# A one-core FFN with layer norm on Trainium2: squares regrouped in SBUF by GpSimd, and h taken ahead of the scaling on VectorE

## The chip, the core and the metric

One core of one Trainium2 chip runs the whole kernel. The metric is the device time of one execution in microseconds. TensorE, VectorE, ScalarE, GpSimd and the DMA queues (most of them issued by SyncE, SP in the profile) work side by side, ordered by semaphores alone.

## What is computed

For each of B = 128 batches, x[b] is a 128x1024 matrix (C x T). A subject index picks one of 8 weight matrices and a bias:

```python
h = einsum('bct,bcd->bdt', x, weights[subjects]) + bias[subjects][:, :, None]
xn = (h - mean(h)) * rsqrt(var(h) + 1e-5) * ln_weight + ln_bias     # over t
out = x + (einsum('bsk,ok->bso', xn, sign(weight)) * max|weight|) * gamma + beta
```

All in float32. The large product is 128 x 1024 x 1024 per batch.

## The kernel before

**Per batch.** x[b] is loaded with c in the partitions, centred by ScalarE (`xc`, with the mean from an accumulated sum), and projected by TensorE with the subject's weights into `h_ps` (`project`, 16 matmul records per batch at L378). VectorE adds the bias and writes `h` (`take_h`, L512). ScalarE multiplies by the layer norm's weight in eight pieces (`hw`, L324), rounds to `hi` (L309), and squares `h` (`sq`, L315). VectorE subtracts to get `lo` = hw - hi (`low_part`, L530). TensorE multiplies hi and lo by the transposed signs, accumulating 32 matmuls of 512 columns in one half of `big_ps` (`large_product`, L410). VectorE scales the product by `rstd` and the output gain (`scale_product`, L491, frees the PSUM half), adds x (`add_x`, L501, into `ys`), and SP stores it. The rows of the output shift are added to x ahead of time (`shift_x`, L520) or, for the first 16 batches, to the stored output by a late GpSimd DMA (`shift_late`).

**The variance.** `h` stands in SBUF with t (within a block of 128) in the partitions and (block, d) along the columns. The norm is over t, so the mean square of each d is a sum over partitions and blocks, and it is wanted with d in the partitions. So `sum_partitions(b)` reduces `sq` with a transposing reduction to `sq_turn` (128x32, L536), waits for it, reduces it to `sq_group` (128x4, L541), and SP's `regroup_squares(b)` writes this to DRAM (`sq_dram`), waits, and reads it back in four small DMAs into `sq_own` (128x5, with epsilon in the fifth column). `variance(b)` sums it (L549), and GpSimd's `inverse_deviation(b)` raises it to the power -0.5 (`rstd`, 128x1, L728).

**Order of the work.** Every engine's order is written out by hand. TensorE runs project(i+1), then large_product(i). h_ps has one buffer: project(i+1) waits until h of batch i is taken. big_ps has two halves: large_product(i) waits for hi(i), lo(i) and for the scaling of batch i-2. VectorE's window i is scale_product(i-1), take_h(i+1), add_x(i-1), shift_x or other early work, variance(i), low_part(i+1), sum_partitions(i+1). The first batches are written out ahead of the windows. There, before window 2, VectorE does sum_partitions(0), take_h(2), sum_partitions(1), make_gain, variance(0), low_part(2), scale_product(0), add_x(0), variance(1), sum_partitions(2). `make_gain` waits for the maxima of the weights, which SP broadcasts through DRAM (`w_max_dram`, L242). ScalarE's window i is the centring of batch i+2, then hw, hi and sq of batch i+1. SP's `turn_around(b)` is store(b), load(b+8) and regroup_squares(b+2), in this order, in one queue. The last batch's product is cut into parts of 512, 256 and 256 columns (L422), each scaled and added at once (L694, L698).

Of the kernel before, what the change touches and what calls it, by code (L numbers as in the profile page):

```python
# [39 lines left out]
P = 128  # L40
# [14 lines left out]
def adaln_ffn(nc, x, subject, bias, cond_w, weight, gamma, beta, ln_w, ln_b, out):  # L55
# [4 lines left out]
    with ctx:  # L60
# [41 lines left out]
        sq_group = sb("sq_group", [P, NQ])  # L102
        sq_own = sb("sq_own", [P, NQ + 1])
        var_eps = sb("var_eps", [P, 1])
# [17 lines left out]
        sq_dram = nc.dram_tensor("sq_dram", (NQ, Q, NQ), f32).ap()  # L122
# [55 lines left out]
        sq_grouped = sem("sq_grouped")  # L178
        sq_put = sem("sq_put")
        own_free = sem("own_free")  # L180
        sq_got = sem("sq_got")
# [15 lines left out]
        def _(sp):  # L197
# [8 lines left out]

            def regroup_squares(b, first=False):

                sp.wait_ge(sq_grouped, b + 1)
                sp.dma_start(sq_dram.rearrange("g d q -> (g d) q"), sq_group[:]).then_inc(sq_put, 16)  # L210
                if not first:
                    sp.wait_ge(var_done, b)
                    sp.sem_inc(own_free, 1)
                sp.wait_ge(sq_put, 16 * (b + 1))
                for q in range(NQ):
                    sp.dma_start(sq_own[q * Q:(q + 1) * Q, 0:NQ], sq_dram[:, :, q].rearrange("g d -> d g"),
                                 allow_slow_non_contiguous=True).then_inc(sq_got, 16)
# [26 lines left out]
            load(4, 4)  # L244
            sp.wait_ge(eps_made, 1)
            regroup_squares(0, first=True)
            load(5, 5)
            sp.wait_ge(sq_got, 16 * NQ)
            regroup_squares(1)
            load(6, 6)  # L250
            load(7, 7)

            def turn_around(b, slot):
                store(b, slot % 2)
                load(b + UNROLL, slot)
                regroup_squares(b + 2)
# [13 lines left out]
            for b in range(B - UNROLL, B - 1):  # L270
                store(b, b % 2)
                if b + 2 < B:
                    regroup_squares(b + 2)
# [211 lines left out]
        def _(dve):  # L485
            def scale_product(b, u):
# [3 lines left out]
                dve.wait_ge(rstd_done, b + 1)  # L490
                nc.vector.scalar_tensor_tensor(scaled[:], big_ps[:, par, :], rstd[:, par:par + 1],  # L491
# [41 lines left out]
            def sum_partitions(b, first=False):  # L533

                dve.wait_ge(squared, b + 1)
                nc.vector.tensor_reduce(sq_turn[:], sq[:].rearrange("p (n d) -> p n d", d=Q),  # L536
# [228 lines left out]
```

## Time and profile before

| what | value |
|---|---|
| median of 3 runs | 1201.15 us (1200.79 to 1203.09) |
| the profiled execution | 1203.75 us, its span 1201.9 us |
| TensorE busy | 98% of the span |
| TensorE weight loads | 1010.6 us, 84% |
| VectorE | 958.2 us, 80% |
| ScalarE | 884.6 us, 74% |
| GpSimd | 116.2 us, 10% |
| mean granted TensorE clock | 0.995 |
| DMA | 150.27 MB in 135662 packets, 97882 of them under 512 B |

The span is the time from the first to the last instruction of the profiled execution; some 1.9 us of its time lie outside. Shares of busy time are means over the whole span. In the list of costliest groups, each row is a line, an engine, an operation and its tiles, with its busy time, the mean of one, and what ended the idle time before it. In the timeline, neighbouring instructions of one group are merged, so a row's duration is from the start of the first to the end of the last; a bracket gives idle time before it and its releaser.

### The profile page before, as it was taken

Reading aid. Unit: us, or ns where it says so; the run is one execution under the profiler, and the core shown is the slowest. Engines: PE = TensorE matmul, PEld = TensorE weight load, DVE = VectorE, ACT = ScalarE, POOL = GpSimd, SP = SyncE. Lnnn points to the kernel's source line nnn. Section 1 sums busy time; section 2 is a strip of 40 time slices with the busy share of each in tenths; the row PEclk is TensorE's granted clock in tenths of the full one; section 3 lists DMA queues with packets and bytes.
Section 4 is the critical chain, followed back from the end, with each engine's and each line's share of the span. In section 5 each row is a group of like instructions: output and inputs, shape, how many; then the busy total and the mean of one; then the engine's idle time right before and its main releaser. Section 6 shows DMA issues by size and latency. Waiting matters only on the chain.

```text
span 1201.9 us, 20793 instructions
## 1 busy us (share of the span) xinstructions
PE 1183.0 (98%) x6252; PEld 1010.6 (84%) x6254; DVE 958.2 (80%) x1057; ACT 884.6 (74%) x1793; POOL 116.2 (10%) x154
## 2 busy tenths in 40 slices
PE   8799999999999999999999999999999999999998
PEld 5688888888888888888888888888888888888887
DVE  7588778878878778877887878788788788788886
ACT  7577777777777777777777777787777777777773
POOL 1010000111010111101110101100000000000011
PEclk9899999999999999999999999999999999999999
DMA  7343443454444454435444444443433433443412
GB/s 280 110 139 107 130 133 105 135 146 123 123 140 123 123 139 134 128 111 141 136 123 123 142 121 123 135 128 106 131 113 105 132 114 105 123 122 105 123 53 71
DMA packets 135662, 150.27 MB, mean 125 GB/s; under 512 B 97882, under 2 KB 99291, under 8 KB 135644
## 3 DMA queue, kind: packets, MB, share of 16 engines
q1 hardware_dynamic: 132296, 141.69, 38.4%
q0 software_dynamic: 2304, 8.39, 4.3%
q10 hardware_dynamic: 1044, 0.01, 0.1%
q14 instruction: 13, 0.11, 0.0%
q8 instruction: 5, 0.08, 0.0%
HBM read 74.26 MB, written 75.76 MB: 125 GB/s over the span
## 4 chain that ended last, share of the span: by engine, by line
issue 87%; POOL 9%; PE 1%; DMA 1%; DVE 1%; ACT 0%; POOLq 0%; SPq 0%; DVEq 0%
POOL rstd L728 8%; POOL out L735 1%; DMA sq_dram<-sq_group 0%; PE idle_ps L443 0%; PE h_ps L378 0%; PE h_ps L449 0%; PE big_ps L436 0%; DVE h L512 0%; ACT hw L324 0%; ACT hi L309 0%; DMA sq_own<-sq_dram 0%; POOL hw L714 0%; POOLq L727 0%; PE big_ps L410 0%; DMA ys<-in_fside_8xS 0%
## 5 line engine op out<-in xcount | busy, mean ns | idle before, releaser
L410 PE MATMUL big_ps<-signT,hi 128*128 128x512 f32 x2032 | 641.9, 396 | 10.5 <-DVE scaled L491 5.8
L410 PE MATMUL big_ps<-signT,lo 128*128 128x512 f32 x2032 | 631.0, 391 | 0.0
L324 ACT ACTIVATE hw<-h,lnw_t 128x128 f32<-128x128 f32 x1016 | 311.7, 389 | 281.9 <-DVE h L512 281.9
L410 PEld LDWEIGHTS big_ps<-signT,lo 128*128 128x128 f32 x2032 | 382.9, 188 | 81.7
L410 PEld LDWEIGHTS big_ps<-signT,hi 128*128 128x128 f32 x2032 | 373.9, 189 | 83.4 <-issue 11.3
L378 PEld LDWEIGHTS h_ps<-subj_w,xc 128*128 128x128 f32 x2048 | 248.2, 191 | 10.1 <-issue 0.3
L378 PE MATMUL h_ps<-subj_w,xc 128*128 x2048 | 249.2, 275 | 0.0
L530 DVE TENSOR_TENSOR lo<-hw,hi 128x1024 fp32r<-128x1024 f32 x127 | 155.7, 1226 | 97.9 <-ACT hi L309 97.8
L728 POOL TENSOR_TENSOR rstd<-var_eps,neg_half 128x1 f32<-128x1 f32 x128 | 97.5, 762 | 1064.0 <-DVE var_eps L549 1064.0
L512 DVE TENSOR_TENSOR h<-h_ps,bias_dev 128x1024 f32<-128x1024 f32 x128 | 156.2, 1220 | 28.3 <-PE h_ps L378 22.0
L491 DVE SCALAR_TENSOR_TENSOR scaled<-big_ps,rstd,out_gain 128x1024 f32<-128x1024 f32 x127 | 162.1, 1276 | 5.2 <-issue 4.5
L536 DVE TRANSPOSE_TENSOR_REDUCE sq_turn<-sq 128x32 f32<-128x1024 f32 x128 | 158.4, 1238 | 0.0
L309 ACT ACTIVATE hi<-hw 128x1024 fp32r<-128x1024 f32 x128 | 135.7, 1060 | 4.9 <-POOL hw L714 0.9
L315 ACT ACTIVATE sq<-h 128x1024 f32<-128x1024 f32 x128 | 133.6, 1044 | 1.5 <-DVE sq_turn L536 1.5
L549 DVE TENSOR_REDUCE var_eps<-sq_own 128x1 f32<-128x5 f32 x128 | 20.0, 156 | 87.3 <-DMA sq_own<-sq_dram 85.5
L501 DVE TENSOR_TENSOR ys<-scaled,first_xs 128x1024 f32<-128x1024 f32 x64 | 77.8, 1216 | 0.0
L501 DVE TENSOR_TENSOR ys<-scaled,w_rows 128x1024 f32<-128x1024 f32 x63 | 76.6, 1216 | 0.0
L301 ACT ACTIVATE xc<-first_xs,x_mean_neg 128x1024 f32<-128x1024 f32 x64 | 73.6, 1150 | 3.2
L301 ACT ACTIVATE xc<-w_rows,x_mean_neg 128x1024 f32<-128x1024 f32 x64 | 73.6, 1150 | 2.1
L520 DVE TENSOR_TENSOR first_xs<-first_xs,out_shift 128x1024 f32<-128x1024 f32 x56 | 68.2, 1219 | 0.0
L520 DVE TENSOR_TENSOR w_rows<-w_rows,out_shift 128x1024 f32<-128x1024 f32 x56 | 68.2, 1218 | 0.0
L293 ACT ACTIVATE x_copy<-first_xs 128x1024 f32<-128x1024 f32 x64 | 66.7, 1042 | 1.9 <-DMA first_xs<-in_x 1.9
(54 smaller groups left out, 261.6 us busy)
## 6 DMA issues: line engine op xcount, KB each, us to landing
out<-ys SPq DMA_DIRECT2D x127, 512.0 KB, 2.9
first_xs<-in_x SPq DMA_DIRECT2D x64, 512.0 KB, 4.0
w_rows<-in_x SPq DMA_DIRECT2D x64, 512.0 KB, 4.1
sq_own<-sq_dram SPq DMA_DIRECT2D x512, 0.5 KB, 2.1
out<-out_shift POOLq DMA_DIRECT2D x16, 512.0 KB, 6.8
w_rows<-in_L_ffn_weight SPq DMA_DIRECT2D x8, 512.0 KB, 9.3
sq_dram<-sq_group SPq DMA_DIRECT2D x128, 2.0 KB, 1.4
subj_w<-in_L_cond_weights SPq DMA_DIRECT2D x1, 512.0 KB, 8.1
```

What stands on the lines that cost most here:

```text
L301: nc.scalar.activation(xc[:, par, :], xs(u), ACT.Identity, bias=x_mean_neg[:, par:par + 1]).then_inc(centred, 1)
L309: nc.scalar.activation(hi[:, par, :], hw[:, par, :], ACT.Copy).then_inc(hi_done, 1)
L324: last = nc.scalar.activation(hw[:, par, k * P:(k + 1) * P], h[:, par, k * P:(k + 1) * P], ACT.Copy, scale=lnw_t[:, k:k + 1])
L378: last = nc.tensor.matmul(h_ps[:, k * P:(k + 1) * P], xc[:, par, k * P:(k + 1) * P], subj_w[:, bass.ds(s, 1), :].rearrange("c a d -> c (a ...
L410: return nc.tensor.matmul(big_ps[:, par, o:o + HALF], part[:, par, k * P:(k + 1) * P], signT[:, k, o:o + HALF], start=(k == 0 and part is hi),
L491: nc.vector.scalar_tensor_tensor(scaled[:], big_ps[:, par, :], rstd[:, par:par + 1], out_gain[:], ALU.mult, ALU.mult).then_inc(big_read, 1)
L501: nc.vector.tensor_tensor(ys[:, u % 2, :], scaled[:], xs(u), ALU.add)\
L512: nc.vector.tensor_tensor(h[:, par, :].rearrange("p (k d) -> p k d", k=K), h_ps[:].rearrange("p (k d) -> p k d", k=K), bias_dev[:, bass.ds ...
L520: nc.vector.tensor_tensor(xs(u), xs(u), out_shift[:], ALU.add).then_inc(shifted, 1)
L530: nc.vector.tensor_tensor(lo[:, par, :], hw[:, par, :], hi[:, par, :].bitcast(f32), ALU.subtract).then_inc(lo_done, 1)
L536: nc.vector.tensor_reduce(sq_turn[:], sq[:].rearrange("p (n d) -> p n d", d=Q), AX.X, ALU.add, apply_transpose=True).then_inc(sq_turned, 1)
L728: nc.gpsimd.tensor_tensor(rstd[:, par:par + 1], var_eps[:], neg_half[:], ALU.pow).then_inc(rstd_done, 1)
```

## The change

The squares no longer go through DRAM. `sum_partitions` stops at `sq_turn`. GpSimd's `gather_squares(b)` copies its four groups of 32 partitions next to each other into `sq_side` (32 x 4 x 33, epsilon in the last column), `variance(b)` reduces this to `var_side` (32x4), and `inverse_deviation(b)` takes the power of all four columns in `rstd_side` and copies each to its 32 partitions of `rstd`. On GpSimd the gather of batch b+1 comes behind the power of batch b. SP's `regroup_squares` is gone from its queue, and x of batches 4 to 7 is loaded without anything in between. On VectorE a window now begins with take_h(i+1), then scale_product(i-1), variance(i), add_x(i-1), the early work or shift, low_part(i+1), sum_partitions(i+1). The scaling waits also for the x-addition of the batch before. Window 2 is replaced by an order written out: variance(0) stands ahead of sum_partitions(1), and take_h(3), low_part(3), dot_with_lnb(0) and scale_product(1) are placed one by one.

```diff
--- sync
-            def regroup_squares(b, first=False):
-                sp.wait_ge(sq_grouped, b + 1)
-                sp.dma_start(sq_dram.rearrange("g d q -> (g d) q"), sq_group[:]).then_inc(sq_put, 16)
-                if not first:
-                    sp.wait_ge(var_done, b)
-                    sp.sem_inc(own_free, 1)
-                sp.wait_ge(sq_put, 16 * (b + 1))
-                for q in range(NQ):
-                    sp.dma_start(sq_own[q * Q:(q + 1) * Q, 0:NQ], sq_dram[:, :, q].rearrange("g d -> d g"),
-                                 allow_slow_non_contiguous=True).then_inc(sq_got, 16)
...
-            load(4, 4)
-            sp.wait_ge(eps_made, 1)
-            regroup_squares(0, first=True)
-            load(5, 5)
-            sp.wait_ge(sq_got, 16 * NQ)
-            regroup_squares(1)
-            load(6, 6)
-            load(7, 7)
+            for b in range(FIRST_SLOTS, UNROLL):
+                load(b, b)
             def turn_around(b, slot):
                 store(b, slot % 2)
                 load(b + UNROLL, slot)
-                regroup_squares(b + 2)
--- vector
+            def scale_product(b, u, first=False):
                 dve.wait_ge(big_done, b + 1)
                 dve.wait_ge(rstd_done, b + 1)
+                if not first:
+                    dve.wait_ge(y_done, b)
...
             def sum_partitions(b, first=False):
                 dve.wait_ge(squared, b + 1)
+                if not first:
+                    dve.wait_ge(sq_gathered, b)
                 nc.vector.tensor_reduce(sq_turn[:], sq[:].rearrange("p (n d) -> p n d", d=Q),
                                         AX.X, ALU.add, apply_transpose=True).then_inc(sq_turned, 1)
-                dve.wait_ge(sq_turned, b + 1)
-                if not first:
-                    dve.wait_ge(sq_put, 16 * b)
-                nc.vector.tensor_reduce(sq_group[:], sq_turn[:].rearrange("p (k q) -> p q k", k=K),
-                                        AX.X, ALU.add).then_inc(sq_grouped, 1)
             def variance(b, first=False):
-                dve.wait_ge(sq_got, 16 * NQ * (b + 1))
-                if not first:
-                    dve.wait_ge(rstd_done, b)
-                nc.vector.tensor_reduce(var_eps[:], sq_own[:], AX.X, ALU.add).then_inc(var_done, 1)
+                dve.wait_ge(sq_gathered, b + 1)
+                if first:
+                    dve.wait_ge(eps_made, 1)
+                else:
+                    dve.wait_ge(rstd_side_done, b)
+                nc.vector.tensor_reduce(var_side[:], sq_side[:], AX.X, ALU.add).then_inc(var_done, 1)
...
             sum_partitions(0, first=True)
             take_h(2, 2, True)
-            dve.wait_ge(sq_grouped, 1)
+            variance(0, first=True)
             sum_partitions(1)
             make_gain()
-            variance(0, first=True)
             low_part(2, 0, True)
-            scale_product(0, 0)
+            scale_product(0, 0, first=True)
+            take_h(3, 3, True)
+            variance(1)
             add_x(0, 0, None, False)
-            variance(1)
             sum_partitions(2)
+            low_part(3, 1, True)
+            dot_with_lnb(0)
+            scale_product(1, 1)
+            variance(2)
+            add_x(1, 1, None, False)
+            sum_partitions(3)
             def window(i, u, stores, late, between):
+                take_h(i + 1, u + 1, True)
                 scale_product(i - 1, u - 1)
-                take_h(i + 1, u + 1, True)
+                variance(i)
                 add_x(i - 1, u - 1, stores, late)
                 between(i + 1, u + 1)
-                variance(i)
                 low_part(i + 1, (u + 1) % 2, True)
                 sum_partitions(i + 1)
-            for i in range(2, LATE + 1):
-                window(i, i, (i - 1) // 2 if i >= 3 else None, False, early_work)
+            for i in range(3, LATE + 1):
+                window(i, i, (i - 1) // 2, False, early_work)
...
             for i in range(B - UNROLL + 1, B):
-                scale_product(i - 1, i - 1)
                 if i + 1 < B:
                     take_h(i + 1, i + 1, True)
+                scale_product(i - 1, i - 1)
+                variance(i)
                 add_x(i - 1, i - 1, (i - 1) // 2, True)
-                variance(i)
--- gpsimd
-            nc.gpsimd.memset(sq_own[:, NQ:], EPS).then_inc(eps_made, 1)
+            nc.gpsimd.memset(sq_side[:, :, T // Q:], EPS).then_inc(eps_made, 1)
+            def gather_squares(b, first=False):
+                pool.wait_ge(sq_turned, b + 1)
+                if not first:
+                    pool.wait_ge(var_done, b)
+                for g in range(NQ):
+                    last = nc.gpsimd.tensor_copy(
+                        sq_side[:, :, g * K:(g + 1) * K].rearrange("d q k -> d k q"),
+                        sq_turn[g * Q:(g + 1) * Q, :].rearrange("d (k q) -> d k q", k=K))
+                last.then_inc(sq_gathered, 1)
             def inverse_deviation(b, par, steady):
                 pool.wait_ge(var_done, b + 1)
+                if b:
+                    pool.wait_ge(rstd_done, b)
+                nc.gpsimd.tensor_tensor(rstd_side[:], var_side[:], neg_half[0:Q, :].broadcast_to([Q, NQ]),
+                                        ALU.pow).then_inc(rstd_side_done, 1)
+                pool.wait_ge(rstd_side_done, b + 1)
                 if steady:
                     pool.wait_ge(big_read, b - 1)
-                nc.gpsimd.tensor_tensor(rstd[:, par:par + 1], var_eps[:], neg_half[:],
-                                        ALU.pow).then_inc(rstd_done, 1)
+                for q in range(NQ):
+                    last = nc.gpsimd.tensor_copy(rstd[q * Q:(q + 1) * Q, par:par + 1], rstd_side[:, q:q + 1])
+                last.then_inc(rstd_done, 1)
...
+            gather_squares(0, first=True)
             for b in range(B):
                 inverse_deviation(b, b % 2, b >= 2)
+                if b + 1 < B:
+                    gather_squares(b + 1)
                 n, rest = divmod(b - (LATE + 3), APART)
```

## Rows read from the trace of the kernel before

**Rows 1.** The page, part 1: busy us, share of the span, number of instructions.
```profile
PE 1183.0 (98%) x6252; PEld 1010.6 (84%) x6254; DVE 958.2 (80%) x1057; ACT 884.6 (74%) x1793; POOL 116.2 (10%) x154
```

**Rows 2.** Timeline of TensorE (start us, us, what): projections of batches 5, 58, 127.
```profile
70.71 1.95 PE L378 MATMUL h_ps<-subj_w,xc 128*128 x16
...
551.60 1.95 PE L378 MATMUL h_ps<-subj_w,xc 128*128 x16
...
1180.61 1.95 PE L378 MATMUL h_ps<-subj_w,xc 128*128 x16
```

**Rows 3.** Timeline of all engines in the start, 32 to 54 us.
```profile
33.84 0.21 DVE L541 TENSOR_REDUCE sq_group<-sq_turn 128x4 f32<-128x32 f32 x1
...
34.36 0.33 SPq L242 DMA_DIRECT2D w_rows<-w_max_dram  x1
...
34.69 1.23 DVE L512 TENSOR_TENSOR h<-h_ps,bias_dev 128x1024 f32<-128x1024 f32 x1 [0.64 <-issue]
...
38.43 1.06 ACT L309 ACTIVATE hi<-hw 128x1024 fp32r<-128x1024 f32 x1
...
39.84 1.39 PE L378 MATMUL h_ps<-subj_w,xc 128*128 x11
...
43.70 0.16 DVE L549 TENSOR_REDUCE var_eps<-sq_own 128x1 f32<-128x5 f32 x1 [2.19 <-DMA sq_own<-sq_dram]
43.81 1.22 DVE L530 TENSOR_TENSOR lo<-hw,hi 128x1024 fp32r<-128x1024 f32 x1
43.94 1.50 POOL L728 TENSOR_TENSOR rstd<-var_eps,neg_half 128x1 f32<-128x1 f32 x1 [23.15 <-DVE var_eps L549]
45.56 1.28 DVE L491 SCALAR_TENSOR_TENSOR scaled<-big_ps,rstd,out_gain 128x1024 f32<-128x1024 f32 x1 [0.53 <-POOL rstd L728]
...
53.16 1.23 DVE L512 TENSOR_TENSOR h<-h_ps,bias_dev 128x1024 f32<-128x1024 f32 x1 [0.53 <-issue]
```

**Rows 4.** Timeline of TensorE in the start: large products of batches 2, 3 and 4.
```profile
46.98 1.19 PE L410 MATMUL big_ps<-signT,hi 128*128 128x512 f32 x2 [5.76 <-DVE scaled L491]
...
61.74 0.70 PE L410 MATMUL big_ps<-signT,hi 128*128 128x512 f32 x2 [2.91 <-issue]
...
72.42 0.71 PE L410 MATMUL big_ps<-signT,hi 128*128 128x512 f32 x2
```

**Rows 5.** Busy time by stretch: PE, PEld, DVE, ACT, POOL, granted clock, DMA share, GB/s.
```profile
45.00:55.00 10.00, 8.02 (x24) 6.44 (x25) 7.09 (x9) 0.58 (x2) 1.00 (x2) 0.66 0.53 160
...
62.00:66.00 4.00, 4.00 (x12) 3.10 (x12) 3.96 (x5) 0.61 (x3) 0.05 (x1) 0.58 0.29 110
...
600.00:800.00 200.00, 198.60 (x1044) 170.11 (x1044) 160.20 (x176) 149.57 (x306) 21.21 (x27) 1.00 0.46 126
```

**Rows 6.** Timeline of all engines around a gap of TensorE in the middle.
```profile
662.73 0.16 DVE L549 TENSOR_REDUCE var_eps<-sq_own 128x1 f32<-128x5 f32 x1 [3.08 <-DMA sq_own<-sq_dram]
...
664.14 0.70 PE L410 MATMUL big_ps<-signT,hi 128*128 128x512 f32 x2 [0.88 <-issue]
```

**Rows 7.** Waits over the whole span: us in total, times, longest us.
```profile
DVE var_eps L549 <- DMA sq_own<-sq_dram: 85.5, 78, 4.0
```

**Rows 8.** Timeline of the end: TensorE's parts, the first scaling, the last addition.
```profile
1193.08 0.39 PE L422 MATMUL big_ps<-signT,lo 128*128 128x512 f32 x1
...
1196.33 0.75 DVE L694 SCALAR_TENSOR_TENSOR scaled<-big_ps,rstd,out_gain 128x512 f32<-128x512 f32 x1 [0.66 <-POOL rstd L728]
...
1197.02 0.28 PE L422 MATMUL idle_ps<-signT,lo 128*128 128x256 f32 x1
...
1199.09 0.42 DVE L698 TENSOR_TENSOR ys<-scaled,w_rows 128x256 f32<-128x256 f32 x1
```

**Rows 9.** GpSimd's small instructions: a group of the lines view, and line L728 (ns).
```profile
L707 POOL TENSOR_SCALAR_AFFINE_SELECT ident<-ident 128x128 bf16<-128x128 bf16 x1 | 0.3, 295 | 0.2 <-POOL ident L705 0.2
...
L728 POOL TENSOR_TENSOR rstd<-var_eps,neg_half x128: 549/550/1612, 43.9 to 1195.7; 128x1 f32<-128x1 f32 x128
```

**Rows 10.** Transfers into w_rows issued from 30 to 50 us, by the tile's view.
```profile
DMA to landing us min/median/max: 3.5/3.7/5.5
```

More of the change, by code:

```diff
@@ L101, in adaln_ffn @@
         sq_turn = sb("sq_turn", [P, T // Q])
-        sq_group = sb("sq_group", [P, NQ])
-        sq_own = sb("sq_own", [P, NQ + 1])
-        var_eps = sb("var_eps", [P, 1])
+        sq_side = sb("sq_side", [Q, NQ, T // Q + 1])
+        var_side = sb("var_side", [Q, NQ])
+        rstd_side = sb("rstd_side", [Q, NQ])
         w_max_wide = sb("w_max_wide", [P, Q])
@@ L121, in adaln_ffn @@
         lnb_dram = nc.dram_tensor("lnb_dram", (K, NQ, Q), f32).ap()
-        sq_dram = nc.dram_tensor("sq_dram", (NQ, Q, NQ), f32).ap()
         big_ps = ps("big_ps", [P, 2, T])
@@ L177, in adaln_ffn @@
         sq_turned = sem("sq_turned")
[L178 to L181, printed above, removed]
+        sq_gathered = sem("sq_gathered")
+        rstd_side_done = sem("rstd_side_done")
         var_done = sem("var_done")
@@ L271, in _ @@
                 store(b, b % 2)
-                if b + 2 < B:
-                    regroup_squares(b + 2)
             for n, (o, width) in enumerate(LAST_PARTS):
@@ L485, in _ @@
         def _(dve):
-            def scale_product(b, u):
+            def scale_product(b, u, first=False):
                 par = u % 2
@@ L688, in _ @@
             dve.wait_ge(rstd_done, B)
+            dve.wait_ge(y_done, B - 1)
             dve.wait_ge(shifted, B - LATE)
```

## The prediction, made before the changed kernel was run

> **What bounds the kernel now.** I read the page's busy times first. TensorE is busy for 1183.0 of 1201.9 us [rows 1], so almost the only time to be had is TensorE's idle time, and time in which it ran at its lower clock. Next I asked the timeline for the starts of the 16 projection matmuls of each batch, because they mark TensorE's period. From batch 5 (70.71) to batch 127 (1180.61) there are 122 periods in 1109.90 us. An undisturbed stretch, batch 5 to batch 58, takes 480.89 us for 53, which is 9.0734 us each [rows 2]. 122 of these would be 1106.95 us, so **2.95 us** were lost in the middle. Ahead of batch 5 the loss is larger. Projection 3 ends at 41.23 [rows 3], and then TensorE sits idle for 5.76 us before the large product of batch 2, and for 2.91 us before that of batch 3 [rows 4]. Over the ten microseconds around the first restart the granted clock is 0.66 [rows 5], which means the 1.2 GHz level for 6.8 us of them.
>
> What ends the gaps is read from VectorE. In the start its order is: partition sum and grouping of batch 0's squares (33.84), h of batch 2 (34.69), the same sum and grouping for batch 1 (the grouping waits for a DMA), the gain, variance 0 at 43.70 (2.19 us idle for another DMA), lo of batch 2 at 43.81, scaling 0, after 0.53 us for its rstd, from 45.56 to 46.84 [rows 3]. TensorE's batch 2 starts 0.14 us later, because it writes the PSUM half which that scaling frees. hi of batch 2 was there at 39.49 [rows 3], so the DMA round trip is what is late. The second gap is its echo: h of batch 3 is taken only at 53.16, 11.9 us after its projection ended [rows 3], and what is made from it comes too late for TensorE, which starts that product at 61.74 [rows 4]. In the middle a variance wait of 3.08 us pushes the lo behind it to 662.8, and TensorE idles 0.88 us until 664.14 [rows 6]. All variance waits on DMAs add up to 85.5 us [rows 7], nearly all of them covered by TensorE. At the end the same wait holds variance 127 and with it rstd, so that the first part is scaled at 1196.33, though TensorE's last matmul of that part started at 1193.08 and ended at 1193.47 [rows 8].
>
> **The change part by part.** *DMAs and grouping.* Per batch five small DMAs, three waits in SP's queue and one reduction of 0.21 us on VectorE [rows 3] go. SP then only stores and loads, and x of batches 5 to 7 is asked for some microseconds earlier. This is worth nothing by itself. VectorE's variance has the same form with 33 columns in place of 5 on 32 partitions. I price it at the same 0.16 us.
>
> *GpSimd's new work.* Per batch: four copies of 32x32, a power on 32x4 in place of 128x1, and four copies of 32x1. No row shows a copy on GpSimd. The nearest are the selection over 128x128 at 0.295 us, which bounds a small copy from above if cost follows size, and the power at 0.55 us undisturbed [rows 9]. I take 0.2 us for a copy, since it is nearer to the selection in kind, with 0.1 and 0.55 us as the ends. Both are above nothing, as the copies didn't exist. The power may take up to 4 x 0.55 = 2.2 us if its cost goes by column. The gather is then 0.8 us (0.4 to 2.2) and power plus spreading 1.35 us (0.95 to 4.4). In the steady window the gather begins when the partition sum ends, and VectorE first does h (1.2 us) and the scaling (1.28 us [rows 3]) ahead of the variance, so 2.4 us cover it even at its upper end. The spread rstd is wanted by the scaling of the next window, about 8 us behind the variance. Both are hidden, and GpSimd at 0.8 + 1.35 (at most 6.6) us stays under 9.07. Behind its waits in GpSimd's queue stand the 16 late shift DMAs; nothing near waits for them.
>
> A power on GpSimd takes 0.55 us at the median but up to 1.6 us [rows 9]; that of batch 0 took 1.50 us, started 0.13 us after lo, and ended 0.41 us after it [rows 3], while lo kept its 1.22 us. So GpSimd waits out a VectorE pass with two SBUF inputs. After a variance come three such passes (ys, the shift, lo) back to back: power and copies may slip behind each boundary, 3.7 us in all, and still land before the next scaling. The gather lies beside h and the scaling, which read one operand from PSUM, and was free of this.
>
> The Trainium skill ("SBUF — State Buffer", Who interferes with whom) says that such a VectorE instruction and a GpSimd instruction that reads SBUF exclude each other for a whole instruction, and that whichever starts first wins. By that rule VectorE can lose as well; that is the third rival below.
>
> *h ahead of the scaling.* h of the next batch waits for its projection, which ends 1.95 us into TensorE's period. The scaling, before at the head, goes behind it. Counted from the period's start: h at 2.1, scaling 3.2 to 4.5, variance, ys, shift, then lo. lo needs hi: h ends at 3.3, hi starts 2.51 us behind it (35.92 to 38.43) and takes 1.06 us [rows 3], so hi is there at 6.9, and lo ends by 8.3. TensorE wants it when the product follows the projection by 1.71 us (70.71 to 72.42 [rows 2, 4]): at 9.07 + 1.71 = 10.8. Slack 2.5 us, and the freed PSUM half is ready 6 us early. Cost nothing. If the cover goes, each microsecond beyond 2.5 costs one per batch.
>
> *The start, as it should now run.* The first partition sum still ends at about 33.8. h of batch 2 starts 0.2 us earlier (no grouping ahead of it, the stall of 0.64 us kept), at 34.45, and ends at 35.7. Gather 0 is done by 34.8 (upper end 36.1), variance 0 at about 35.7, sum 1 to 37.1. The gain then waits for the broadcast maxima: the DMA went out at 34.36 [rows 3] and transfers into that tensor around it took 3.7 us to land at the median [rows 10]: 38.1. Its two passes take 1.1 us: 39.2. hi of batch 2 is ready at 39.49 - 0.2 = 39.3. lo 39.35 to 40.6, scaling 0 40.5 to 41.8, as rstd 0 is ready before 39. TensorE: 41.8 + 0.14 = **41.9 in place of 46.98**. It would be free by 41.2, so a gap of 0.7 us stays. The 0.88 us gap in the middle brought no lower clock (the granted clock over 600 to 800 us is 1.00 [rows 5]), so I take full clock. Product 2 is 9.07 - 1.71 = 7.36 us long, so projection 4 starts at 49.3. h of batch 3 follows scaling 0 with the 0.53 us stall that it showed before [rows 3]: 42.3 to 43.5. Then hw to 46.1, hi to 47.1, lo 47.2 to 48.4, a dot product of one pass to 49.6, scaling 1 to 50.9. TensorE is ready for product 3 at 49.28 + 1.71 = 51.0: the two are level, start 51.04. Variance 1 (43.5) and its rstd (about 46.2) lie in cover; gather 2 may wait for lo 3 and the dot but is wanted only at 50.8. Then h of batch 4 at 53.3, lo of batch 4 to 59.5, wanted at 60.1. From there each window gains slack. Projection 5 thus starts at 51.04 + 7.36 = **58.4 in place of 70.71: 12.3 us**.
>
> *Middle.* No variance waits for a DMA: **2.95 us**. *End.* Sum 127 ends near 1189.7 on the old time line, its gather by 1191, variance 127 comes behind scaling 126 at 1191.8. The power waits for ys until 1193.1; rstd by 1194.4 (upper end 1196). Parts are scaled as TensorE brings them, the last at 1197.45 (TensorE's last matmul starts at 1197.02 [rows 8]), and its ys ends at 1198.35 in place of 1199.51 [rows 8]: **1.15 us** (0.4 at the upper end). The work behind it, the last store, is as before.
>
> Sum: 12.3 + 2.95 + 1.15 = 16.4 us. Span 1201.9 - 16.4 = 1185.5; the profiled execution had 1.85 us around its span (1203.75), so **1187.3 us**. The profiled execution lies 2.6 us above the median of 1201.15. The 2.95 us of stalls in the middle can account for that: without them it would be at 1200.8, like the fastest run. As the new kernel has none of them, I leave 1187.3 as it is.
>
> **The rivals.** (1) *The start gives back only part.* Everything there now hangs on the maxima's DMA and on hi 2. If that DMA lands 1.8 us later (5.5 us is the longest in that view [rows 10]), the gap before batch 2 is 2.6 us, close to the gap of 2.91 us, behind which the clock was 0.58 over 62 to 66 us [rows 5], that is 3.4 us at 1.2 GHz and 1.7 us lost, and rstd or dot may miss the level point at 51.0 by a microsecond. 1187.3 + 1.8 + 1.7 + 1 = 1191.8; 1189 to 1194. For it: two points without slack. Against it: each link was taken from a row.
> (2) *The variance wait only changes its name.* If a gather took 3 to 5 us, VectorE would wait for it as it did for the DMA: the middle's 2.95 us and the end's 1.15 us stay, and 2 or 3 us of the start: 1194 to 1197; with more, no change, 1201. Against it: 0.55 us for a much dearer operation.
> (3) *Slower.* GpSimd's reads hold back VectorE's passes. Five of them (power and spreading) fall beside the three two-input passes. VectorE's window is 7.6 us, 1.5 us under TensorE's. From 0.3 us held per read it decides: at 0.55 us it is 7.6 + 2.75 = 10.35 us, 1.28 us more than 9.07, 122 times: 156 us, 1343 us. The Trainium skill's exclusion rule, as told above, is what would make this happen. Against it: lo and the shift kept their 1.22 us beside every power, and several of the five should queue behind the pass, not ahead of it.
>
> **How the numbers follow.** Forecast (1185 to 1189) 0.58; a lower basis, the profiled execution being long for another reason (1184 to 1185) 0.07; rival 1 (1189 to 1194) 0.20; rival 2 with a gain 0.05, without one 0.03; rival 3 0.07. The range 1184 to 1194 leaves 0.15 outside. About 0.2% (2.4 us) is what a measurement of this kernel can tell from no change. Faster 0.90, same 0.03, slower 0.07.
>
> **What the new profile would show.** Right: no idle of TensorE over 1 us after 35 us, product 2 starting near 42 and projection 5 near 58.4, every later period 9.07; small GpSimd copies near 0.2 us; no variance waiting; the last ys about 2.4 us ahead of the span's end. Wrong: VectorE's gain waiting beyond 38.5; a clock of 0.5 behind 42 us; GpSimd copies over 0.5 us with VectorE's variance waiting for them; ys, shift or lo longer than 1.25 us or idle ahead of them; periods over 9.07.

## The result, and the profile after

The changed kernel takes 1187.04 us (median of 5 runs, 1186.74 to 1188.61), the kernel before 1201.15 us beside it (also 5 runs, 1199.86 to 1208.28). The ratio is 0.9875, 95% interval 0.9848 to 0.9901: 14.1 us faster, forecast 1187.3 us. Its profiled execution took 1188.61 us with a span of 1186.8 us; it is the longest of the five. From profiled execution to profiled execution the gain is 1203.75 - 1188.61 = 15.1 us.

The page of the changed kernel, first busy time, then the rows of its fifth part for what is new on GpSimd and for VectorE's passes:

```profile
PE 1177.9 (99%) x6253; PEld 1007.2 (85%) x6254; DVE 943.1 (79%) x929; ACT 884.8 (75%) x1793; POOL 614.6 (52%) x1178
...
L723 POOL TENSOR_TENSOR rstd_side<-var_side,neg_half 32x4 f32<-32x4 f32 x128 | 276.0, 2156 | 409.7 <-DVE var_side L526 409.7
L729 POOL COPY rstd<-rstd_side 32x1 f32<-32x1 f32 x512 | 199.0, 389 | 23.8
L713 POOL COPY sq_side<-sq_turn 32x32 f32<-32x32 f32 x512 | 121.0, 236 | 116.4 <-DVE sq_turn L516 100.6
L508 DVE TENSOR_TENSOR lo<-hw,hi 128x1024 fp32r<-128x1024 f32 x127 | 154.4, 1216 | 4.8 <-ACT hi L285 4.7
L479 DVE TENSOR_TENSOR ys<-scaled,first_xs 128x1024 f32<-128x1024 f32 x64 | 78.2, 1221 | 1.2
```

GpSimd went from 116 to 615 us of busy time, five times [rows 1], and it costs nothing: it still idles for 410 us waiting for VectorE's variance alone. A gather copy takes 0.24 us in the mean. The wait of 85.5 us of the variance for DMAs [rows 7] has no row any more.

The start, in the timeline of the changed kernel (start us, us, engine, what):

```profile
33.91 1.07 POOL L713 COPY sq_side<-sq_turn 32x32 f32<-32x32 f32 x4 [13.08 <-DVE sq_turn L516]
...
34.39 0.34 SPq L227 DMA_DIRECT2D w_rows<-w_max_dram  x1
...
35.02 0.28 DVE L526 TENSOR_REDUCE var_side<-sq_side 32x4 f32<-32x132 f32 x1
...
35.38 1.01 POOL L723 TENSOR_TENSOR rstd_side<-var_side,neg_half 32x4 f32<-32x4 f32 x1 [0.39 <-DVE var_side L526]
36.45 0.83 POOL L729 COPY rstd<-rstd_side 32x1 f32<-32x1 f32 x4
...
39.34 1.95 PE L354 MATMUL h_ps<-subj_w,xc 128*128 x16
39.60 0.29 DVE L577 TENSOR_REDUCE w_max_all<-w_rows 128x1 f32<-128x128 f32 x1 [3.15 <-DMA w_rows<-w_max_dram]
...
40.79 1.23 DVE L508 TENSOR_TENSOR lo<-hw,hi 128x1024 fp32r<-128x1024 f32 x1
...
41.93 1.28 DVE L469 SCALAR_TENSOR_TENSOR scaled<-big_ps,rstd,out_gain 128x1024 f32<-128x1024 f32 x1
...
43.35 0.70 PE L386 MATMUL big_ps<-signT,hi 128*128 128x512 f32 x2 [2.07 <-DVE scaled L469]
...
44.60 1.92 POOL L723 TENSOR_TENSOR rstd_side<-var_side,neg_half 32x4 f32<-32x4 f32 x1 [6.20 <-DVE var_side L526]
...
50.73 1.95 PE L354 MATMUL h_ps<-subj_w,xc 128*128 x16
```

Variance 0 runs at 35.02, not at 43.70 [rows 3]. What VectorE waits for now is the broadcast of the maxima, 3.15 us, until 39.6; the gain, lo and the scaling follow in a row, and TensorE starts product 2 at 43.35, not at 46.98. The gap is 2.07 us in place of 5.76, and that of 2.91 us before product 3 [rows 4] is gone. TensorE's clock over the same stretches (columns as in [rows 5]):

```profile
45.00:55.00 10.00, 10.00 (x53) 8.54 (x53) 8.86 (x10) 6.23 (x13) 7.97 (x16) 1.00 0.45 153
62.00:66.00 4.00, 4.00 (x19) 3.27 (x19) 4.00 (x5) 2.92 (x10) 1.66 (x2) 1.00 0.00 0
600.00:800.00 200.00, 200.00 (x1060) 171.80 (x1059) 159.92 (x155) 151.19 (x311) 107.10 (x204) 1.00 0.42 129
```

1.00 in all three, where two were 0.66 and 0.58, and in the middle TensorE is never idle. From projection 4 on every period is 9.07 or 9.08 us, without an exception. The end:

```profile
1179.56 0.83 POOL L729 COPY rstd<-rstd_side 32x1 f32<-32x1 f32 x4
1180.43 0.75 DVE L678 SCALAR_TENSOR_TENSOR scaled<-big_ps,rstd,out_gain 128x512 f32<-128x512 f32 x1 [1.80 <-POOL rstd L729]
...
1183.48 0.48 DVE L678 SCALAR_TENSOR_TENSOR scaled<-idle_ps,rstd,out_gain 128x256 f32<-128x256 f32 x1 [0.71 <-PE idle_ps L398]
1183.99 0.42 DVE L682 TENSOR_TENSOR ys<-scaled,w_rows 128x256 f32<-128x256 f32 x1
```

The first scaling still waits 1.80 us for rstd, but the last one waits for TensorE. From the start of projection 127 (1166.74) to the end of the last ys it is 17.67 us; before it was 1199.51 - 1180.61 = 18.90 [rows 2, 8].

### The profile page after: what moved, and what is told of

The parts are those of the page before. It is cut to its first block, busy times and chain, and to the rows that moved or that the text cites. A ratio compares the mean times of both kernels' runs of the same rounds, so it can differ in the third digit from the quotient of the medians.

```text
span 1186.8 us, 20966 instructions
## 1 busy us (share of the span) xinstructions
PE 1177.9 (99%) x6253; PEld 1007.2 (85%) x6254; DVE 943.1 (79%) x929; ACT 884.8 (75%) x1793; POOL 614.6 (52%) x1178
## 4 chain that ended last, share of the span: by engine, by line
PE 98%; DMA 1%; DVE 1%; ACT 0%; issue 0%; POOL 0%; DVEq 0%; POOLq 0%
PE big_ps L386 77%; PE h_ps L354 19%; PE big_ps L398 0%; DMA w_rows<-w_max_dram 0%; PE idle_ps L419 0%; PE h_ps L425 0%; PE big_ps L412 0%; DVE h L490 0%; ACT hw L300 0%; ACT hi L285 0%; PE idle_ps L398 0%; POOL hw L698 0%; DMA w_max_dram<-w_max_turn 0%; DMA ys<-in_fside_8xS 0%; DVE scaled L469 0%
## 5 line engine op out<-in xcount | busy, mean ns | idle before, releaser
L723 POOL TENSOR_TENSOR rstd_side<-var_side,neg_half 32x4 f32<-32x4 f32 x128 | 276.0, 2156 | 409.7 <-DVE var_side L526 409.7
L729 POOL COPY rstd<-rstd_side 32x1 f32<-32x1 f32 x512 | 199.0, 389 | 23.8
L713 POOL COPY sq_side<-sq_turn 32x32 f32<-32x32 f32 x512 | 121.0, 236 | 116.4 <-DVE sq_turn L516 100.6
L508 DVE TENSOR_TENSOR lo<-hw,hi 128x1024 fp32r<-128x1024 f32 x127 | 154.4, 1216 | 4.8 <-ACT hi L285 4.7
L479 DVE TENSOR_TENSOR ys<-scaled,first_xs 128x1024 f32<-128x1024 f32 x64 | 78.2, 1221 | 1.2
L479 DVE TENSOR_TENSOR ys<-scaled,w_rows 128x1024 f32<-128x1024 f32 x63 | 77.0, 1222 | 1.1
```

The lines of the kernel that those rows point to most:

```text
L479: nc.vector.tensor_tensor(ys[:, u % 2, :], scaled[:], xs(u), ALU.add)\
L508: nc.vector.tensor_tensor(lo[:, par, :], hw[:, par, :], hi[:, par, :].bitcast(f32), ALU.subtract).then_inc(lo_done, 1)
L723: nc.gpsimd.tensor_tensor(rstd_side[:], var_side[:], neg_half[0:Q, :].broadcast_to([Q, NQ]), ALU.pow).then_inc(rstd_side_done, 1)
L729: last = nc.gpsimd.tensor_copy(rstd[q * Q:(q + 1) * Q, par:par + 1], rstd_side[:, q:q + 1])
```

## The experiments

Each was run beside the kernel before. Times are medians of four or five runs; e5, e8, e9 and e11 have one run each. The variants start from the changed kernel unless said otherwise. The first projection starts at 10.96 to 12.35 us in the profiled executions, so intervals between projections compare two kernels better than absolute starts do.

**e1: the SBUF path alone**, VectorE's order as before.

```diff
             sum_partitions(0, first=True)
             take_h(2, 2, True)
-            variance(0, first=True)
             sum_partitions(1)
             make_gain()
+            variance(0, first=True)
             low_part(2, 0, True)
...
             def window(i, u, stores, late, between):
-                take_h(i + 1, u + 1, True)
                 scale_product(i - 1, u - 1)
-                variance(i)
+                take_h(i + 1, u + 1, True)
                 add_x(i - 1, u - 1, stores, late)
                 between(i + 1, u + 1)
+                variance(i)
                 low_part(i + 1, (u + 1) % 2, True)
```

> The squares go through SBUF and GpSimd as in the changed kernel, but VectorE keeps the whole order of the kernel before (scaling ahead of h, variance late in the window, window 2 not written out). Theory (both parts are needed at the start; the middle's stalls come from the DMA alone): every period from batch 8 on is 9.07 us, no DMA wait of the variance. At the start variance 0 comes behind the gain (40.8), its power of 1.9 us waits for lo 2, rstd 0 at about 44.5, scaling 0 ends near 45.8, TensorE's product 2 starts near 46, the clock falls behind that gap, projection 5 near 65: about 1192 to 1193 us. A side effect is possible: in the old order the scaling follows the variance after lo and the partition sum only (2.4 us), while the power (2.2 to 3 us) and the spreading (0.8 to 1 us) take up to 4 us, so VectorE could wait 1.5 us per window at the scaling; its window is then about 9.1 us and periods may exceed 9.07. Rival A (the SBUF path is all): 1187. Rival B (the order is all): 1201.

Measured 1191.49 us, ratio 0.9917 (0.9892 to 0.9943). All periods from projection 5 on are 9.07: the middle's stalls were the DMA's. The start is as told:

```profile
39.10 1.93 POOL L716 TENSOR_TENSOR rstd_side<-var_side,neg_half 32x4 f32<-32x4 f32 x1 [4.96 <-DVE var_side L526]
...
42.03 1.28 DVE L469 SCALAR_TENSOR_TENSOR scaled<-big_ps,rstd,out_gain 128x1024 f32<-128x1024 f32 x1 [1.89 <-POOL rstd L722]
...
43.47 0.90 PE L386 MATMUL big_ps<-signT,hi 128*128 128x512 f32 x2 [3.06 <-DVE scaled L469]
```

So of the 14.1 us some 9.8 (1201.3 - 1191.5) come with the SBUF path alone. In the start the share is read from TensorE: from projection 3 to projection 5 it takes 31.43 us before, 23.11 here (38.47 to 61.58) and 20.46 in the changed kernel. The side effect did not come: here VectorE idles over 1 us ahead of lo (148.3 us in all, for hi), and in that hole the power runs undisturbed (1053 ns mean against 2156).

**e2: the order alone**, squares through DRAM: the kernel before with the changed kernel's VectorE order, as in the diff ahead.

> VectorE has the order of the changed kernel, the squares still go through DRAM as before. Theory: at the start variance 0 waits for its DMA at 43.7 as before and now holds back the second partition sum and the gain too, so scaling 0 ends near 48.7 and product 2 starts near 49; projection 5 near 68. In the windows the variance stands 4.3 us behind the partition sum, and the round trip takes 5.3 us, so VectorE waits a microsecond in each; with the late shift's DMAs beside it more, and the stalls of the middle grow from 2.95 us to 5 to 15 us. Sum: no gain, 1200 to 1212 us. Rival B (the order is all of the gain): 1187 to 1190.

Measured 1397.46 us, ratio 1.1632 (1.1601 to 1.1662): slower by 196 us. The sign was right and the size wrong by far. I had counted the wait against VectorE's slack and not seen that it closes a ring. Its timeline:

```profile
446.32 1.24 DVE L538 TRANSPOSE_TENSOR_REDUCE sq_turn<-sq 128x32 f32<-128x1024 f32 x1
447.69 0.21 DVE L543 TENSOR_REDUCE sq_group<-sq_turn 128x4 f32<-128x32 f32 x1
447.93 0.32 SPq L210 DMA_DIRECT2D sq_dram<-sq_group  x1
...
449.90 1.75 SPq L216 DMA_DIRECT2D sq_own<-sq_dram  x4
...
453.31 0.16 DVE L551 TENSOR_REDUCE var_eps<-sq_own 128x1 f32<-128x5 f32 x1 [2.16 <-DMA sq_own<-sq_dram]
```

From the end of the partition sum (447.56) to the variance it is 5.8 us, and from there ys, shift, lo and the next sum take 4.85. The next round trip can't start earlier. 10.65 us is also the mean period from projection 4 to 127: (1368.68 - 58.58) / 123. The round trip varies: it is near 5.3 us in most windows and 8 to 10 us in 17 of them, and 5.8 us is its mean as well as this window's. The work behind it stays at 4.85. In the old order four passes stood on the DMA's side of the ring and only lo and the sum behind the variance, so that it closed below TensorE's 9.07. The order is therefore no gain of its own; it is only possible with a short regrouping.

**e3: lo of batch 2 ahead of the gain.**

```diff
-            make_gain()
             low_part(2, 0, True)
+            make_gain()
```

> The changed kernel with one swap at the start: lo of batch 2 ahead of the gain, so that it is made while VectorE would wait for the maxima. Theory (the gap of 2.07 us before product 2 is gain, lo, scaling in a row behind the landing of the maxima at 39.6): lo 2 at 38.6, gain 39.8 to 40.8, scaling 0 to 42.1, product 2 at 42.2 in place of 43.35, everything behind it 1.1 us earlier: 1185.9 us. Rival (something else releases TensorE, such as x of batch 4 or h of batch 3 later on): 1187.0.

Measured 1186.99 us (1186.69 to 1187.25), level with the changed kernel. Its profile has a gap of 1.03 us, not 2.07, but its maxima landed in 4.0 us and not in 5.2, and e5 shows 0.91 us for the unchanged order at that landing: the swap earned nothing. hi of batch 2 ended at 37.66, when the maxima had just landed (33.51 + 4.0), so lo and the gain only changed places.

**e4: a longer gap on purpose.**

```diff
             low_part(2, 0, True)
+            for n in range(3):
+                if n:
+                    dve.wait_ge(delayed, n)
+                nc.vector.tensor_tensor(scaled[:], bias_dev[:].rearrange("p s d -> p (s d)"), bias_dev[:].rearrange("p s d -> p (s d)"), ALU.add).then_inc(delayed, 1)
+            dve.wait_ge(delayed, 3)
             scale_product(0, 0, first=True)
```

> The changed kernel with three full passes of VectorE (3.6 us, a sum that nobody reads, overwritten by the scaling) put ahead of scaling 0. It measures what a gap of TensorE costs besides its own length. Theory: the gap before product 2 grows from 2.07 to 5.7 us, as long as the gap before (5.76), and the clock falls behind it as it did there: 3.6 us of idle time and 2.6 to 3.4 us of matmuls at 1.2 GHz, 1193.2 to 1194 us. Rival (the clock follows something else): granted clock 1.00, 1190.6 us.

Measured 1192.87 us. The gap was 4.66 us (the maxima landed 1.2 us earlier than in the profile after), and the clock fell:

```profile
45.00:55.00 10.00, 9.02 (x34) 7.38 (x35) 8.86 (x11) 6.85 (x14) 5.93 (x10) 0.83 0.29 106
```

From projection 3 to 4 it is 15.41 us, 6.34 over 9.07: 4.66 of idle time and 1.7 more. The same sum in the other kernels: 8.53 = 5.76 + 2.8 before, 4.90 = 3.06 + 1.8 in e1 (granted clock 0.94 and 0.89 over 35 to 45 and 45 to 55 us), 2.32 = 2.07 + 0.25 in the changed kernel at full clock. As 0.25 us stand there at full clock too, the clock's own share is some 1.4, 2.5 and 1.6 us. The length of the gap alone does not decide, as e9 shows further down: behind a gap of 3.10 us its clock stayed at 1.00.

**e5: the changed kernel again**, for a second profile.

> The changed kernel once more, for a second profiled execution of it. Theory (in the first one the broadcast of the maxima took 5.2 us to land, against 4.0 us in the profiles of three variants, and this is what made product 2 start 1.4 us later than forecast): the maxima land about 4.0 us behind their issue, the gap before product 2 is 0.9 us in place of 2.07, projection 5 starts within 0.3 us of 58.4 (or 0.9 us ahead of that, if projection 0 starts at 11.0 as in two of the variants). Rival (5.2 us belongs to this kernel): gap 2.07 again.

```profile
38.24 0.29 DVE L577 TENSOR_REDUCE w_max_all<-w_rows 128x1 f32<-128x128 f32 x1 [1.98 <-DMA w_rows<-w_max_dram]
39.13 1.95 PE L354 MATMUL h_ps<-subj_w,xc 128*128 x16
...
41.99 0.71 PE L386 MATMUL big_ps<-signT,hi 128*128 128x512 f32 x2 [0.91 <-DVE scaled L469]
...
49.34 1.95 PE L354 MATMUL h_ps<-subj_w,xc 128*128 x16
...
58.42 1.83 PE L354 MATMUL h_ps<-subj_w,xc 128*128 x15
```

1187.2 us, landing 4.0 us. Forecast for product 2 and projections 4 and 5: 41.9, 49.3, 58.4. This execution runs 0.2 us ahead of the first from projection 3 on (39.13 against 39.34); the other 1.2 us of difference at product 2 are the landing of one DMA, 4.0 or 5.2 us.

**e6: the new start with the old windows.** From window 3 to the last, VectorE's order is that of e1's diff.

> SBUF path and the written-out second batch of the changed kernel, but from window 3 on VectorE's order of the kernel before (scaling, h, x-addition, shift, variance, lo). Theory (of the reordering only the start earns anything, as TensorE sets the period of every window in both): 1187.0 us, periods 9.07 from batch 5 on. Rival (h ahead of the scaling in the windows earns the 4.4 us by which the SBUF path alone stays behind): 1191.5 us.

Measured 1187.96 us (1187.61 to 1188.52), 0.9 us over the changed kernel. One period, projection 5 to 6, is 9.81 us, with TensorE idle for 0.47 us; all later ones are 9.07. The written-out second batch carries the gain; the order of the windows earns 0.9 us, where they begin, and nothing per window.

**e7: more reads on GpSimd.**

```diff
+                for n in range(12):
+                    nc.gpsimd.tensor_copy(spare[:, n, :], const_in[:])
                 for q in range(NQ):
                     last = nc.gpsimd.tensor_copy(rstd[q * Q:(q + 1) * Q, par:par + 1], rstd_side[:, q:q + 1])
```

> The changed kernel with twelve more copies of 32x32 per batch on GpSimd, between the power and the spreading, from and to tiles that nobody else uses. They fall beside ys, the shift and lo. At 0.23 to 0.27 us each they add about 3.1 us, so GpSimd has some 8 us of work in a period of 9.07. Theory (a two-input pass of VectorE that has begun holds GpSimd back, and hardly the other way round): ys, shift and lo stay at 1.22 us (up to 1.25), periods 9.07, 1187.0 us. Rival (each GpSimd read that is under way holds back the next pass of VectorE until it ends): each of three passes starts up to 0.25 us late, 0.8 us per window, of which VectorE's slack of 1.8 us covers all: the same time, but passes over 1.3 us or idle time ahead of them. Rival 3 of the prediction (passes wait for GpSimd's whole queue): periods above 9.07.

Measured 1190.76 us, which neither 1187.0 nor the rivals had. In the windows nothing happened: lo's mean is 1226 ns (1216), that of ys 1222 (1221), and every period from projection 6 on is 9.07. The 3.7 us are at the ends: periods 4 and 5 were 9.38 and 9.99 us, and rstd of the last batch came later, so that the first part was scaled 3.61 us after VectorE was free, not 1.80. GpSimd has room in the windows, not at the edges.

**e8 and e9: the ring, on purpose.**

```diff
+                for n in range(16):
+                    nc.gpsimd.tensor_copy(spare[:, n, :], sq_turn[0:Q, :])
                 for g in range(NQ):
                     last = nc.gpsimd.tensor_copy(
```

> The changed kernel with sixteen more copies of 32x32 ahead of the four of each gather, so that a gather takes about 5.4 us in place of 1.07. Theory (with the variance right behind the scaling, a ring closes through it: partition sum, regrouping, variance, ys, shift, lo, next partition sum; the ring is regrouping + 4.9 us and decides from a regrouping of 4.2 us): periods of 5.5 + 4.9 = 10.4 us, 1187 + 122 x 1.33 = 1349 us. The order-alone kernel fits the same ring: 5.8 us of DRAM round trip + 4.85 = 10.65, which is its mean period. Rival A (GpSimd's own work of 9.4 us per batch is the bound): periods 9.4, 1227 us. Rival B (the variance wait is covered as before): 1187.

Measured 1192.9 us. I had mis-sized the copies: sixteen to a row took 2.39 us, 0.15 each, so the regrouping came to 3.5 us, under the 4.2 at which the ring should begin. The windows kept 9.07 us and the two edges lost: in the start a landing of 5.3 us, a gap of 2.22 us before product 2 and one of 1.94 us before product 4; at the end variance 127 waited 2.25 us for the gather, and from projection 127 to the span's end it is 21.6 us, 20.0 in e5. e9 has 28 in place of 16:

> The changed kernel with 28 more copies ahead of the four of each gather. The 16 more of the run before took 0.15 us each, not 0.27, so its regrouping of 3.5 us stayed under the 4.2 us from which the ring through the variance should decide, and its windows kept 9.07 us. Now the regrouping is 28 x 0.15 + 1.07 = 5.3 us. Ring theory: periods of 5.3 + 0.06 + 4.9 = 10.3 us, 1187 + 122 x 1.2 = 1333 us (the start adds a few us). Rival A (GpSimd's own work decides: 5.3 + 2.0 + 0.85 = 8.2 us, or 9.3 where the power waits for two passes): 9.07 to 9.3, 1195 to 1220 us. Rival B (hidden): periods 9.07, 1195 us.

```profile
408.64 4.11 POOL L714 COPY spare<-sq_turn 32x32 f32<-32x32 f32 x28 [0.74 <-DVE sq_turn L517]
...
412.70 1.06 POOL L716 COPY sq_side<-sq_turn 32x32 f32<-32x32 f32 x4
413.79 0.28 DVE L527 TENSOR_REDUCE var_side<-sq_side 32x4 f32<-32x132 f32 x1 [2.91 <-POOL sq_side L716]
```

Measured 1332.65 us. The regrouping is 5.2 us (408.58 to 413.79), the variance waits 2.9 us in most windows (386.2 us in all) and comes every 10.05 us = 5.2 + 4.85; in most of the first seventeen windows and in the last ones the regrouping is 5.8 us and the period 10.66. The ring decides, as forecast: no effect per window at 3.5 us, 1.0 us per window at 5.2, and the forecast 4.2 us lies between the two. GpSimd itself is not the bound, as it still waits 0.74 us for each partition sum.

The start of e9 also bears on the clock. Its product 2 came behind a gap as long as e1's, but the granted clock (columns as in [rows 5]) did not fall, and from projection 3 to 4 it is 12.42 us = 9.07 + 3.10 + 0.25:

```profile
44.68 0.70 PE L387 MATMUL big_ps<-signT,hi 128*128 128x512 f32 x2 [3.10 <-DVE scaled L470]
...
44.00:52.00 8.00, 7.32 (x32) 6.10 (x33) 5.42 (x7) 4.93 (x12) 7.42 (x29) 1.00 0.20 68
```

**e10: lo of batch 2 on GpSimd.**

```diff
             make_gain()
-            low_part(2, 0, True)
             scale_product(0, 0, first=True)
...
+                if b == 0:
+                    pool.wait_ge(sq_gathered, 2)
+                    pool.wait_ge(hi_done, 3)
...
+                    nc.gpsimd.tensor_tensor(lo[:, 0, :], hw[:, 0, :], hi[:, 0, :].bitcast(f32), ALU.subtract)\
+                      .then_inc(lo_done, 1)
```

> The changed kernel with lo of batch 2 made by GpSimd in place of VectorE, so that VectorE goes from the gain straight to scaling 0. Theory (what is left of the gap before product 2, 0.91 us when the maxima land in 4.0 us, is gain, lo and scaling in a row on VectorE): scaling 0 ends 1.15 us earlier, GpSimd's lo takes 2.36 us from hi 2 (38.5) to 41.0, product 2 follows projection 3 at 41.1 with no gap: 1186.2 us. Rival (GpSimd's lo waits for the gain's pass on VectorE and ends at 41.7): 1186.9 us, no better.

```profile
38.68 2.37 POOL L748 TENSOR_TENSOR lo<-hw,hi 128x1024 fp32r<-128x1024 f32 x1 [0.26 <-POOL sq_side L713]
38.97 2.64 DVE L580 TENSOR_SCALAR out_gain<-out_gain,w_max_all 128x1024 f32<-128x1024 f32 x1
```

Measured 1187.76 us, no better. Neither expectation held: it was not GpSimd that waited. GpSimd's lo had begun first, and VectorE's gain, 0.75 us elsewhere, lasted 2.64 us, until 0.56 us behind the end of lo.

**e11: the maxima alone on the DMA engines.**

```diff
+            sp.wait_ge(w_max_got, 16)
             for b in range(FIRST_SLOTS, UNROLL):
                 load(b, b)
```

> The changed kernel, but SP waits for the maxima to land before it asks for x of batches 4 to 7. It tests whether these four loads of 512 KB, now in one row behind the broadcast of the maxima, are what makes its landing take 4.0 to 5.3 us. Theory (they share the DMA engines): landing near 2.0 us, the gap before product 2 is closed by 0.5 us or more (hi 2 comes next, 38.5), but x of batch 4 lands some 3 us later. About 1186.5 to 1188. Rival (the broadcast's own time): 4.0 us again.

One run, 1187.64 us. The maxima landed in 2.8 us, projection 4 followed projection 3 after 9.20 us, so the gap was closed. But x of batch 4 held ScalarE for 2.75 us, which delayed hi of batch 3 and with it lo and scaling 1, and TensorE waited 1.51 us before product 3: the second link without slack took the gain back. From projection 3 to 5 it is 20.03 us, 19.29 in e5.

**e12: x early, the maxima alone, the dot product out of the way.**

```diff
+            sp.wait_ge(signed, K)
+            for b in range(FIRST_SLOTS, UNROLL - 1):
+                sp.wait_ge(w_max_step, b + 1)
+                load(b, b)
             sp.wait_ge(w_max_step, K + 2)
             sp.dma_start(w_max_dram, w_max_turn[0:P:Q, :]).then_inc(w_max_put, 16)
...
-            for b in range(FIRST_SLOTS, UNROLL):
-                load(b, b)
+            sp.wait_ge(w_max_got, 16)
+            load(UNROLL - 1, UNROLL - 1)
...
-            dot_with_lnb(0)
             scale_product(1, 1)
             variance(2)
             add_x(1, 1, None, False)
+            dot_with_lnb(0)
```

> The changed kernel with x of batches 4 to 6 asked for as soon as their buffers are free (27 to 30 us, ahead of the maxima), x of batch 7 behind the landed maxima, and the first dot product moved behind scaling 1. Theory: the maxima land in 2.8 us as in the run with the maxima alone, but x of batch 4 is there in time. hi of batch 2 comes last; lo 2 and scaling 0 behind it end at 41.0, product 2 starts within 0.2 us of the end of projection 3, and product 3 waits for nothing, as scaling 1 is 2.3 us earlier than there. 0.8 us better than the changed kernel with its usual landing of 4.0 us: 1186.2 us. Rival (h of batch 3 or another link takes the wait over, as scaling 1 did in the run before): 1187.0 us.

Measured 1186.27 us (1186.03 to 1186.41), ratio 0.986 (0.9835 to 0.9884). The gap is 0.30 us, the one period that is not 9.07 is 9.60, and landing is 2.8 us. All its runs lie below all of the changed kernel's (1186.74 and up), which were taken at another time: the best version, by 0.8 us, of which projection 3 to 4 shows 0.6 (9.60 against 10.21 in e5).

## Why the prediction was right, and where it was not

**The start (12.3 us forecast).** Confirmed in mechanism and, in the second execution, in size: from projection 3 to 5 it takes 19.29 us in place of 31.43, 12.1 us less. In the first profiled execution it was 70.71 - 59.80 = 10.9 us. The term mis-sized there is the landing of the maxima, for which I took the median of several transfers, 3.7 us; it is 4.0 us mostly and 5.2 in that execution. That is rival 1 in a small form: 1.45 us late at product 2. Two entries of my own list went wrong with it: TensorE idled 2.07 us, where none over 1 us was to be left, and the gain waited beyond 38.5, until 39.6. Of the rival's two further terms neither came. The clock stayed at 2.4 GHz behind a gap of 2.07 us, and product 3 did not wait. For the second there is a reason that the forecast had otherwise: it kept two stalls of VectorE ahead of h, 0.64 and 0.53 us, and neither was there. h of batch 2 began at 33.77 and not at 34.45, h of batch 3 at 43.12, right behind scaling 0; scaling 1 ended at 51.53, and TensorE wanted it at 52.43, so this point had 0.9 us of slack and was not level. Idle time of TensorE fell by 5.76 + 2.91 - 2.07 = 6.6 us, and nearly all of the rest of the 10.9 us was matmuls at 1.2 GHz. That a longer gap can bring that price back is shown by e4, though not that every such gap does (e9).

**The split between the parts.** e1 and e6 show what the text argued only as one: the SBUF path gives the middle, the end and about two thirds of the start (31.43 - 23.11 = 8.3 of 12.1 us, at a landing of 4.0 us in e1 as in e5), the written-out batch the last third. h ahead of the scaling was priced at nothing per window, which holds (e6), with 0.9 us at the transition.

**The middle (2.95 us).** Right: no period over 9.08, in the changed kernel and in e1.

**The end (1.15 us).** Measured 18.90 - 17.67 = 1.23 us.

**GpSimd.** A gather copy takes 0.24 us (0.2 forecast), the power on 32x4 1.01 us undisturbed (between 0.55 and 2.2), a spreading copy 0.21 us (0.83 for four). The variance was mis-sized at 0.16 us; over 132 columns it is 0.27. The power behind ys takes more, as forecast: 2.04 us at the median and up to 3.05, where the slip was put at up to 3.7. In the windows all of it lay in cover; at the end the first scaling waits 1.80 us for rstd, which the last one, waiting for TensorE, no longer shows.

**Rival 2** set the change of the wait to a gather of 3 to 5 us. e8 and e9 place it: nothing per window at 3.5 us, a ring of 10.05 us at 5.2, where the text allowed for a return to 1201 us at most. The text has the rule that each microsecond beyond a slack costs one per batch, but this rival did not use it; I missed that a late variance comes round again in every window, the error that e2 made plain.

**Rival 3** (GpSimd's reads hold back VectorE) does not occur in the windows: e7 added twelve reads per batch beside the two-input passes and they kept 1.22 us. But e10 shows the other side of the exclusion, for VectorE's gain beside a long GpSimd pass. The Trainium skill's page "SBUF — State Buffer" (Who interferes with whom) states that whoever comes first holds the shared ports for its whole instruction. The traces agree on both sides: in the changed kernel the power of batch 1 started at 44.60, behind ys at 44.45, and took 1.92 us against 1.01 alone; in e10 the gain started 0.29 us behind GpSimd's lo and took 2.64 against 0.75. I take the windows to be safe because GpSimd's copies are short and its power starts just behind ys; no run tests this apart.

That the forecast for the median came within 0.3 us owes something to chance: it was made on the profiled execution's basis, and the profiled execution after is 1.6 us above its median. On that basis the forecast gain was 16.4 us and the measured one 15.1.

## What to carry to other kernels

Before moving a wait forward in a loop, add up the ring that it closes: what follows it up to the instruction that starts what it waits for, plus that latency, against the period of the bounding engine. Below the period a wait costs nothing, above it costs the difference every time; the same order was worth a gain with a latency of 1.1 us and cost 196 us with 5.8. And at the start of a kernel, where nothing is covered, gaps of the bounding engine can be paid twice, as its clock may fall behind them.

## What was not expected of the hardware

- TensorE's clock: behind idle gaps of 2.07, 2.22 (e8) and 3.10 us (e9) it stayed at 2.4 GHz; behind 2.91 and 5.76 us (before), 3.06 (e1) and 4.66 us (e4) it fell to 1.2 GHz for a time that cost some 1.6, 2.5, 1.6 and 1.4 us. So gaps near 3 us went both ways, and the cost does not grow in step with the length.
- A VectorE multiplication by a scalar, SBUF to SBUF, stretched from 0.75 to 2.64 us beside a GpSimd pass that had begun 0.29 us earlier (e10).
- The broadcast of 512 bytes to 128 partitions took 2.8 us to land alone (e11, e12), 3.7 with one load of 512 KB issued right behind it (before) and 4.0 to 5.3 us with four (e5, e8). What separates 4.0 from 5.3 is not shown.
- GpSimd copies of 32x32 cost 0.15 us each with a contiguous target in a row of 16 or 28, and 0.27 us each, four in a row, where the target's columns are 132 bytes apart (e8, e9). The second kind also reads from other partitions, so which difference costs is not shown.
- A power of GpSimd that starts behind a two-input pass of VectorE can wait for more than that one: beside three such passes in a row it took 4.20 us (e8), against 1.01 alone.
